# A macaron transformer block on eight cores: norm loop split and pipelined, first expert weights loaded earlier, softmax exponential over two key chunks

## What was changed

Three places are touched. In the FFN, the first expert's weights are issued ahead of the norm phase's barrier; the buffers of the norm are doubled and `emit_norm(tc + 1)` is emitted ahead of the transposes of chunk tc; and the gate's work stands in a loop of its own, for which the transposed chunk is read back from h_d. In attention's norm loop the normalised chunk is doubled in the same way. In attention's main loop a step handles two key chunks: the score tiles are 2 tiles of 1024 columns (one for each head) in place of 4 of 512, and one exponential covers 1024 columns.

```diff
         def ffn(inv):
+            load_w3(SW1, w1e_b, w1eT[0], guard=(PE, PE.n))
+            w1mark0 = load_w3(SW1, w1o_b, w1oT[0])
+            W.wait(G, SW2[0])
+            mk = sdma(SW2[0], G, w2_b[0]..., w2T[0, :, 0:512]...)
+            w2mark0 = (mk, 0)
             with ExitStack() as ph:
                 phase_barrier()
                 mt, at, r2 = stats_norm("ffn", tag, ph)
...
+                def emit_norm(tc):
+                    i = tc % 2
                     W.wait(V, AC)
+                    W.wait(V, DV, dv_tr[0])
+                    DV.inc(V.tensor_scalar(u_sb[i][:, :], xv[:, tc, :], ...))
+                    DV.inc(V.tensor_scalar(h1_sb[i][:, :], u_sb[i][:, :], ...))
+                    W.wait(G, DV, dv_h1)
+                    PL.inc(G.tensor_tensor(htm[i][:, :], h1_sb[i][:, :], nw_bc[:, :], ALU.mult))
+                    pl_h[tc] = PL.n
+                    DV.inc(V.scalar_tensor_tensor(xv[:, tc, :], u_sb[i][:, :], 0.5, xv[:, tc, :], ...))
+
+                emit_norm(0)
+                for tc in range(NTC):
+                    if tc + 1 < NTC:
+                        emit_norm(tc + 1)
+                    W.wait(T, PL, pl_h[tc])
                     for dc in range(NDC):
...
-                    W.wait(T, DV, dv_h)
+                def fetch_g(tc, bi):
+                    W.wait(Sy, PE, g_guard[bi])
+                    W.wait(Sy, SHD, shd_mark[tc])
+                    gdma[tc] = (sdma(SH[bi], Sy, gbuf[bi]..., h_d[:, :, tc * 128:(tc + 1) * 128]...), bi)
+
+                fetch_g(0, 0)
+                for tc in range(NTC):
+                    if tc + 1 < NTC:
+                        fetch_g(tc + 1, (tc + 1) % 2)
+                    scn_g, gi = gdma[tc]
+                    W.wait(T, SH[gi], scn_g)
+                    W.wait(T, AC)
                     for dc in range(NDC):
-                        T.matmul(p_lg[:, :], hs[:, dc * 128:(dc + 1) * 128], ...)
+                        T.matmul(p_lg[:, :], gbuf[gi][:, dc * 128:(dc + 1) * 128], ...)
...
-                fetch_w1(0)
-                fetch_w2(0, 0, 0)
+                w1mark[0] = w1mark0
+                w2mark[(0, 0)] = w2mark0
                 fetch_h(0, 0, 0)
...
         def attention():
+                def emit_u(tc):            # utm is doubled
+                    DV.inc(V.tensor_scalar(utm[tc % 2][:, :], xv[:, tc, :], ...))
+                emit_u(0)
                 for tc in range(NTC):
+                    if tc + 1 < NTC:
+                        emit_u(tc + 1)
...
-                p_sc = [... nc.psum_tensor(f"psc{i}", [128, 512], F32) for i in range(4)]
+                p_scw = [... nc.psum_tensor(f"pscw{i}", [128, 1024], F32) for i in range(2)]
...
+                        def emit_sc(hh, kp):
+                            bank = (2 * kp + hh) % 2
+                            W.wait(T, AC, <the exponential of (hh, kp - 1)>)
+                            for half in range(2):
+                                kc = 2 * kp + half
+                                ins = T.matmul(p_scw[bank][:, half * 512:(half + 1) * 512],
+                                               khh[hh][:, kc * 128:(kc + 1) * 128], qhh[hh], ...)
+                            PE.inc(ins)
+                        def emit_exp(hh, kp):
+                            slot = (2 * kp + hh) % 4
+                            AC.inc(Sc.activation(Ebuf[:, slot * 1024:(slot + 1) * 1024],
+                                                 p_scw[(2 * kp + hh) % 2][:, :], AF.Exp, ...))
...
-                        for kc in range(2):
-                            for hh in range(2):
-                                emit_sc(hh, kc)
-                                emit_exp(hh, kc)
+                        for hh in range(2):
+                            emit_sc(hh, 0)
+                            emit_exp(hh, 0)
                         emit_normalize()
-                        for kc in range(16):
-                            if kc + 2 < 16:
+                        for kp in range(8):
+                            if kp + 1 < 8:
                                 for hh in range(2):
-                                    emit_sc(hh, kc + 2)
-                                    emit_exp(hh, kc + 2)
-                            emit_pv(0, kc)
-                            emit_pv(1, kc)
+                                    emit_sc(hh, kp + 1)
+                                    emit_exp(hh, kp + 1)
+                            for half in range(2):
+                                emit_pv(0, 2 * kp + half)
+                                emit_pv(1, 2 * kp + half)
```

More of the change, by code:

```diff
@@ L258, in ffn @@
             tag = f"f{inv}"
+            load_w3(SW1, w1e_b, w1eT[0], guard=(PE, PE.n))
+            w1mark0 = load_w3(SW1, w1o_b, w1oT[0])
+            W.wait(G, SW2[0])
+            mk = sdma(SW2[0], G,
+                      w2_b[0][:, :].rearrange("p (i n) -> p i n", n=512),
+                      w2T[0, :, 0:512].rearrange("(i p) n -> p i n", p=128))
+            w2mark0 = (mk, 0)
             with ExitStack() as ph:
@@ L261, in ffn @@
                 mt, at, r2 = stats_norm("ffn", tag, ph)
-                u_sb = ph.enter_context(nc.sbuf_tensor(f"u{tag}", [128, D], F32))
-                h1_sb = ph.enter_context(nc.sbuf_tensor(f"h1{tag}", [128, D], F32))
-                htm = ph.enter_context(nc.sbuf_tensor(f"htm{tag}", [128, D], BF16))
+                u_sb = [ph.enter_context(nc.sbuf_tensor(f"u{tag}{i}", [128, D], F32))
+                        for i in range(2)]
+                h1_sb = [ph.enter_context(nc.sbuf_tensor(f"h1{tag}{i}", [128, D], F32))
+                         for i in range(2)]
+                htm = [ph.enter_context(nc.sbuf_tensor(f"htm{tag}{i}", [128, D], BF16))
+                       for i in range(2)]
+                gbuf = [ph.enter_context(nc.sbuf_tensor(f"gb2{tag}{i}", [128, D], BF16))
+                        for i in range(2)]
                 hstage = [ph.enter_context(nc.sbuf_tensor(f"hs{tag}{i}", [128, NDC * 128], BF16))
@@ L277, in ffn @@
                 sc_hd = [0, 0]
-                pe_gate = [0, 0]
                 dv_tr = [0, 0]
-                for tc in range(NTC):
-                    hs = hstage[tc % 2]
+                shd_mark = {}
+                pl_h = {}
+                def emit_norm(tc):
+                    i = tc % 2
                     W.wait(V, AC)
-                    DV.inc(V.tensor_scalar(u_sb[:, :], xv[:, tc, :], mt[:, tc:tc + 1],
+                    W.wait(V, DV, dv_tr[0])
+                    DV.inc(V.tensor_scalar(u_sb[i][:, :], xv[:, tc, :], mt[:, tc:tc + 1],
                                            at[:, tc:tc + 1], ALU.subtract, ALU.mult))
                     W.wait(V, DV)
-                    DV.inc(V.tensor_scalar(h1_sb[:, :], u_sb[:, :], r2[:, tc:tc + 1],
-                                           None, ALU.mult))
+                    DV.inc(V.tensor_scalar(h1_sb[i][:, :], u_sb[i][:, :],
+                                           r2[:, tc:tc + 1], None, ALU.mult))
                     dv_h1 = DV.n
                     W.wait(G, DV, dv_h1)
-                    PL.inc(G.tensor_tensor(htm[:, :], h1_sb[:, :], nw_bc[:, :], ALU.mult))
-                    pl_h = PL.n
-                    DV.inc(V.scalar_tensor_tensor(xv[:, tc, :], u_sb[:, :], 0.5,
+                    PL.inc(G.tensor_tensor(htm[i][:, :], h1_sb[i][:, :], nw_bc[:, :],
+                                           ALU.mult))
+                    pl_h[tc] = PL.n
+                    DV.inc(V.scalar_tensor_tensor(xv[:, tc, :], u_sb[i][:, :], 0.5,
                                                   xv[:, tc, :], ALU.mult, ALU.add))
-                    W.wait(T, PL, pl_h)
+                emit_norm(0)
+                for tc in range(NTC):
+                    if tc + 1 < NTC:
+                        emit_norm(tc + 1)
+                    i = tc % 2
+                    hs = hstage[i]
+                    W.wait(T, PL, pl_h[tc])
                     W.wait(T, WGC, wg0)
@@ L297, in ffn @@
                         pt = p_tr[dc % 2]
-                        if dc >= 2:
-                            W.wait(T, DV, dv_tr[dc % 2])
-                        PE.inc(T.transpose(pt[:, :], htm[:, dc * 128:(dc + 1) * 128],
+                        W.wait(T, DV, dv_tr[dc % 2])
+                        PE.inc(T.transpose(pt[:, :], htm[i][:, dc * 128:(dc + 1) * 128],
                                            idb_sb[:, :]))
                         W.wait(V, PE)
-                        W.wait(V, SHD, sc_hd[tc % 2])
-                        W.wait(V, PE, pe_gate[tc % 2])
+                        W.wait(V, SHD, sc_hd[i])
                         DV.inc(V.tensor_copy(hs[:, dc * 128:(dc + 1) * 128], pt[:, :]))
@@ L308, in ffn @@
                     W.wait(Sy, DV, dv_h)
-                    sc_hd[tc % 2] = sdma(
+                    sc_hd[i] = sdma(
                         SHD, Sy,
@@ L312, in ffn @@
                         hs[:, :].rearrange("p (dc f) -> p dc f", f=128))
```

(99 more changed lines are left out.)

## What the kernel has to compute

```python
def ffn(x, ...):                                   # x (8, 2048, 1024) f32
    h = x * rsqrt(mean(x * x) + eps) * norm_w
    logits = flat @ gate_w.T + gate_b              # 8 experts
    vals, idx = top_k(logits, 2); wts = softmax(vals)
    t1 = einsum('td,efd->tef', flat, mlp1_w) + mlp1_b     # f = 2 * 1024
    act = swiglu(t1)
    y = einsum('tei,edi->ted', act, mlp2_w) + mlp2_b
    return x + sum(take(y, idx) * wts)
def attn(x, ...):                                  # 16 heads of 64, rope on Q and K
    scores = einsum('bhqd,bhkd->bhqk', Q, K) / 8
    return einsum(softmax(scores), V) @ wo_w.T + wo_b

x = x + 0.5 * ffn(layernorm(x))
x = x + attn(layernorm(x))
x = x + 0.5 * ffn(layernorm(x))
```

## Where the time went without the edit

| | us |
|---|---|
| median of 2 runs (lowest to highest) | 5392.02 (5254.18 to 5529.85) |
| the profiled execution's own time | 5252.15 |
| its span on the slowest core | 5251.1 |
| norm phase of the first FFN, 43 to 273 us | 230 |
| main loop of attention with the output projection, 2426 to 3484 us | 1058 |
| norm phase of the second FFN, 3484 to 3714 us | 230 |

### Profiler output for the unedited kernel

The page is one execution under the profiler, slowest core; times in us unless marked ns, Lnnn a source line. Parts: engine busy times, 40 slices in busy tenths (PEclk is TensorE's granted clock), DMA queues, the critical chain, the costliest instruction groups (busy, mean ns, idle before and its releaser), DMA issues.

```text
span 5251.1 us, 50901 instructions; the slowest of 8 cores (5237.8 to 5251.1 us)
## 1 busy us (share of the span) xinstructions
PE 3942.7 (75%) x16284; PEld 1593.0 (30%) x16561; DVE 2442.9 (47%) x4103; ACT 1032.5 (20%) x1782; POOL 822.3 (16%) x630
## 2 busy tenths in 40 slices
PE   1269999999999625453777777742499999999997
PEld 0123444444444212120121111111234444444443
DVE  3443655565566535541222222244345556555654
ACT  0010110110011000003657475710001011111110
POOL 1221322222222000000000000002222223222311
PEclk9999999999999757776787778865699999999999
DMA  2033123303331156678222222100330331233132
GB/s 76 20 75 65 42 56 72 74 25 73 65 68 29 23 96 45 44 37 68 35 41 33 41 33 33 33 4 22 70 73 25 65 73 44 53 73 73 33 65 73
DMA packets 388322, 268.16 MB, mean 51 GB/s; under 512 B 221973, under 2 KB 345046, under 8 KB 388064
## 3 DMA queue, kind: packets, MB, share of 16 engines
q1 hardware_dynamic: 309680, 151.55, 16.4%
q0 software_dynamic: 78384, 113.33, 14.2%
HBM read 344.56 MB, written 33.62 MB: 72 GB/s over the span
## 4 chain that ended last, share of the span: by engine, by line
PE 66%; DVE 15%; DMA 6%; issue 5%; ACT 3%; POOL 2%; SPq 1%; DVEq 0%; ACTq 0%; POOLq 0%; another core or an unknown queue 0%
PE pm2f L496 18%; PE pt1ef L436 15%; PE pt1of L443 15%; PE ppv L892 5%; PE psc L872 4%; DVE rz L835 4%; POOL htmf L290 2%; DMA v_d<-vsb 2%; PE pm2f L502 1%; PE pgbf L422 1%; DMA kro_d<-kst 1%; DVE l1f L456 1%; ACT arena L882 1%; DMA arena<-w1eT 1%; DVE hsf L305 1%
## 5 line engine op out<-in xcount | busy, mean ns | idle before, releaser
L436 PE MATMUL pt1ef<-hbf,arena 128*128 128x512 bf16 x4020 | 965.2, 380 | 80.6 <-DMA arena<-w1oT 75.9
L496 PE MATMUL pm2f<-arena,acgf 128*128 128x512 bf16 x4014 | 925.9, 388 | 85.0 <-POOL acgf L477 65.6
L443 PE MATMUL pt1of<-hbf,arena 128*128 128x512 bf16 x4002 | 960.3, 380 | 5.0
L477 POOL TENSOR_TENSOR acgf<-pqf,gbcf 128x512 bf16<-128x512 f32 x512 | 650.2, 1270 | 1724.3 <-DVE pqf L471 1724.3
L507 DVE TENSOR_TENSOR x_sb<-pm2f,x_sb 128x512 f32<-128x512 f32 x512 | 354.2, 692 | 695.5 <-PE pm2f L496 545.1
L882 ACT ACTIVATE arena<-psc,bias_sb 128x512 bf16<-128x512 f32 x1024 | 610.9, 732 | 90.3 <-PE psc L872 89.8
L496 PEld LDWEIGHTS pm2f<-arena,acgf 128*128 128x128 bf16 x4096 | 400.8, 100 | 626.5 <-issue 182.5
L461 ACT ACTIVATE slf<-v0f 128x512 f32<-128x512 f32 x512 | 322.6, 630 | 1317.4 <-DVE v0f L452 1317.2
L436 PEld LDWEIGHTS pt1ef<-hbf,arena 128*128 128x128 bf16 x4096 | 396.3, 98 | 595.2 <-issue 128.5
L443 PEld LDWEIGHTS pt1of<-hbf,arena 128*128 128x128 bf16 x4096 | 401.7, 98 | 485.7 <-issue 4.4
L456 DVE TENSOR_SCALAR l1f<-pt1of,b1o_sb 128x512 f32<-128x512 f32 x512 | 384.5, 751 | 319.1 <-PE pt1of L443 319.1
(11 more groups left out here) (138 smaller groups left out, 1652.9 us busy)
## 6 DMA issues: line engine op xcount, KB each, us to landing
hbf<-h_d SPq DMA_DIRECT2D x64, 1024.0 KB, 5.3
arena<-w1eT POOLq DMA_DIRECT2D x16, 2048.0 KB, 21.6
arena<-w1oT POOLq DMA_DIRECT2D x16, 2048.0 KB, 15.5
arena<-w2T POOLq DMA_DIRECT2D x32, 1024.0 KB, 11.4
vbq<-v_d SPq DMA_DIRECT2D x32, 520.0 KB, 7.7
arena<-kro_d SPq DMA_DIRECT2D x32, 512.0 KB, 3.9
x_sb<-x SPq DMA_DIRECT2D x1, 8192.0 KB
h_d<-hsf SPq DMA_DIRECT2D x32, 256.0 KB, 2.5
```

Source lines behind the costliest of these rows:

```text
L436: ins = T.matmul(p_t1e[bk][:, :], w1e_b[:, dc * D + ic * 128: dc * D + (ic + 1) * 128], hbuf[hb][:, dc * 512:(dc + 1) * 512], start=(dc == ...
L443: ins = T.matmul(p_t1o[bk][:, :], w1o_b[:, dc * D + ic * 128: dc * D + (ic + 1) * 128], hbuf[hb][:, dc * 512:(dc + 1) * 512], start=(dc == ...
L477: PL.inc(G.tensor_tensor(acgv[:, ic, tt * 512:(tt + 1) * 512], pp[bk][:, :], gbc[:, :], ALU.mult))
L496: ins = T.matmul(pm[:, :], acgv[:, ic, tc * 128:(tc + 1) * 128], w2_b[wb][:, ic * 512:(ic + 1) * 512], start=(ic == 0), stop=(ic == NDC - ...
```

## Timing with the edit

The kernel now needs 1.8% less time.

The changed kernel takes 5156.97 us (median of 11 runs), against 5253.37 us (median of 10) for the kernel before. Some executions of both kernels were slower, 5338 us and more, in the changed kernel with the cores of one die at a lower granted clock, and the ratios in this document are over the others alone. The ratio is 0.9815 with a 95% interval of 0.9803 to 0.9827: 1.85% faster, some 97 us. The profiled execution took 5155.0 us.

What follows compares the result with a forecast made beforehand. The prediction took a serial chain per chunk to bound the norm phase, and ScalarE (full clock) or PE (lower clock) attention. Sum: 5254 - 89 + 11 + 11 + 15 = 5202, so about 5200 us, 5135 to 5262 in 8 of 10 cases.

Steps and rivals of the forecast that it cites:

- the likeliest case: Whole kernel: time within 2% of the kernel before, chance 0.77.
- the forecast's terms: FFN norm phases: 89 us gained from the hidden wait, 11 us and 11 us lost to exposed loads of h.
- 32 x 2.78 = 89 us: FFN norm phases: issuing the next chunk's norm first hides VectorE's 2.78 us wait per chunk, 89 us gained.
- The early weight loads brought nothing: FFN, first barrier: it waits for the weights too, so the 75.9 us wait only moves to the norm's front.
- the gate's first reads: Gate's separate loop: its first fetch of h is exposed, about 5.3 us in each FFN, 11 us lost.
- the first MLP loads of h: Behind each FFN's second barrier: first load of h, until now under the weights, is exposed, 2 x 5.3 us lost.
- the step that failed: Attention's main loop: joined exponentials against lost overlap of score matmuls, about 15 us worse in all.
- 55 us gained by joining two exponentials: Attention at the full clock, ScalarE pacing: 512 joined pairs, two thirds of them so paced, save some 55 us.
- the term of 72 us: Attention at the lower clock, PE pacing: lost overlap of score matmuls, an estimated 2.5 steps in 32 blocks, 72 us.
- up to 0.9 us more: Attention at the lower clock: each step of two key chunks loses up to 0.9 us.
- the bound of 0.17: Attention's exponentials: joining two saves at most a fixed part, 0.17 us by the tiniest copy.
- The case that the forecast feared most: Attention: PE stays at the lower clock, all 256 steps lose 0.9 us, 230 in all; time about 5360 us.

## Looking back

### Why the prediction was right, and where a step of it failed

The time, 5157 us, lies in the forecast range of 5135 to 5262 us, and the likeliest case, a gain of under 2%, came true. The forecast gain of about 54 us was 97, though. For the two FFN norm phases the forecast's terms come to 67 us, and 70 were measured. What is missing is attention: its main loop was forecast 15 us longer and came out 19 shorter, and its norm loop, 10 us shorter, had no term. So the range held because it was wide enough for an error of some 43 us.

**The main cause: the transposes no longer wait for GpSimd.** In the FFN norm phase the kernel issues the next chunk's norm ahead of this chunk's transposes. The GpSimd product of 3.19 us then runs beside VectorE's copies of the chunk ahead, and VectorE's wait of 2.78 us per chunk is gone. The forecast put this at 32 x 2.78 = 89 us. With this order alone undone and all else kept, the kernel took 5258 us on a chip where the kernel before takes 5267, a ratio of 0.9987 in place of 0.9815, so the order is worth 90 us; a chunk's norm, transposes and copies took 8.25 us instead of 5.27. The step was right in mechanism and size. The measured 97 us are these 90, 19 of attention's main loop and 10 of its norm loop, less some 18 us by which the FFN norm phases of that run, with the separate gate loop and the early loads but without the order, were longer than before; the four come to 101.

**The early weight loads brought nothing, as forecast.** They are issued ahead of a barrier that waits for every semaphore, theirs included, so TensorE's 75.9 us of waiting ahead of the MLP became VectorE's wait ahead of the statistics (121.8 us, of which the kernel before had 43). With the loads put back behind the norm phase the kernel stood at 0.9797 of the kernel before, no worse than 0.9815. With the loads early and the first barrier not waiting for them it fell to 0.9660 (5090 us on a chip where the kernel before takes 5269), another 81 us: the barrier is what kept the gain away.

**The two new loads of h.** The forecast set 11 us for the gate's first reads, 5.3 us each by the nearest load, and 11 us for the first MLP loads of h, now uncovered. The first measured 3.75 and 3.63 us, so 7 in all and a little over-sized, being a quarter of that load's bytes; the second 6.63 and 5.39, 12 in all. With the weights loaded late again, which covers the second loads, the stretches up to the MLP became 12 us shorter.

**Attention: the step that failed.** The forecast weighed 55 us gained by joining two exponentials against 72 us lost because "a head's two score matmuls follow each other, where neighbours of two heads overlapped". The main loop alone, put into the kernel before, gained 19 us (a ratio of 0.9964).

- The overlap is not lost, so the term of 72 us had nothing under it. The forecast saw two score matmuls of two heads, neighbours in the program, take 0.61 us where two value matmuls took 1.06, and concluded that in another order they would not overlap. Where all four score matmuls of a step are ready, at the head of a block, they take the same time in the old order (heads A, B, A, B) and in the new (A, A, B, B). Kernel before, two steps of one key chunk at the lower clock, then the head of a block:

```profile
2701.81 0.61 PE L872 MATMUL psc<-arena 64*128 64x512 bf16 x2
...
2704.88 0.61 PE L872 MATMUL psc<-arena 64*128 64x512 bf16 x2
...
2718.59 0.38 PE L892 MATMUL ppv<-arena,vbq 128*65 128x512 bf16 x1 [0.20 <-ACT arena L882]
...
2718.90 0.60 PE L872 MATMUL psc<-arena 64*128 64x512 bf16 x4
...
2719.38 2.42 ACT L882 ACTIVATE arena<-psc,bias_sb 128x512 bf16<-128x512 f32 x4 [0.94 <-PE psc L872]
```

Changed kernel, the head of a block:

```profile
2669.88 0.81 PE L947 MATMUL ppv<-arena,vbq 128*65 128x512 bf16 x3 [0.22 <-ACT arena L936]
...
2670.62 0.61 PE L925 MATMUL pscw<-arena 64*128 64x512 bf16 x4
...
2671.32 2.12 ACT L936 ACTIVATE arena<-pscw,bias_sb 128x1024 bf16<-128x1024 f32 x2 [1.58 <-PE pscw L925]
```

- Four score matmuls take 0.60 and 0.61 us. At the lower clock (a granted clock of 0.50 in both stretches) two key chunks, which are four score and four value matmuls, took 3.07 us in the kernel before (2704.88 - 2701.81) and take 3.06 in the changed kernel, where the forecast had up to 0.9 us more. The Trainium skill, TensorEngine Tiling (Array Packing), section Key Properties, says that different tiles can execute weight loads and matmuls in parallel; the trace agrees, also with two matmuls of one head in a row: the four score matmuls, each on half of the array's rows, take 0.61 us, and three value matmuls on all rows 0.81. Which of the four pair up in the array the trace doesn't show.
- The joined exponential takes 1.03 us (4.13 / 4) against 2 x 0.585, so 0.14 us are saved in each pair; the bound of 0.17 held. With the exponentials cut in two again and the new order kept, the main loop took 1077 us in place of 1038.5, and the kernel 34 us more. So the pairs are worth 34 to 38 us, not 55. Part of the saving turns into idle time: at the full clock ScalarE stands 0.34 us in every two steps of the changed kernel, so a step takes 2.23 us where ScalarE alone would need 2.06. With one score tile for each head TensorE can't refill it until its exponential is done; that this is the reason is read from the trace and the program, since more score tiles weren't tried.
- There is a cost of the new order, but another one, for which the forecast had no term. With the exponentials cut in two the loop is 19 us longer than in the kernel before (1077 against 1057.6; 16 as means over eight cores), although ScalarE runs there through 23 exponentials without a gap (13.69 us). A block is one pair of heads in one query tile, and the cost stands at its head: from the last exponential of one block to the first of the next ScalarE idles 0.94 us in the kernel before, and 1.58 us in the new order, with joined and with cut exponentials alike (means over all such places). In between stand one value matmul in the old order and three in the new, and then two score matmuls for the first exponential in place of one. There are 28 such places (7 in each of 4 query tiles), and 28 x 0.64 = 18 us. That the rest of the block nets to about nothing is a difference, not a measurement.

The case that the forecast feared most, TensorE kept at the lower clock through attention, did not come: the granted clock in the main loop averaged 0.80, against 0.78 before.

**What the sum left out.** Attention's own norm loop became 9.7 us shorter (88.2 to 78.5), which the forecast didn't price. The order of issue with the doubled buffer is all that was changed there, and with attention's main loop alone changed it still took 88 us; it wasn't undone by itself.

### What to carry to other kernels

Where a short chain over several engines repeats, issue the next item's head ahead of this item's tail, and size the gain by the idle time ahead of the engine that runs both: 89 us were forecast, 90 measured. A load issued ahead of a barrier is early only if the barrier doesn't wait for it, so look at which wait ends last on the far side. An overlap seen between neighbours in the program doesn't show that it hangs on their order: price its loss from nothing upwards, and look for a place in the trace where more than two such matmuls are ready at once. When a loop's steps are made larger, look also at what now stands between the last item of one round and the first of the next.

### What the runs showed of the hardware that was not expected

The same VectorE operation, a tensor_scalar over 128 x 1024 f32 elements, takes 0.81 us in most chunks and 2.83 us where it is issued while the GpSimd product runs. That happens once in each FFN, where two norms are issued in a row at the head of the loop, and it does so on all eight cores; in the kernel before, and with the order of issue alone undone, none of the 32 took over 0.82 us. Timeline of the changed kernel:

```profile
105.61 0.81 DVE L298 TENSOR_SCALAR uf<-x_sb,mf,af 128x1024 f32<-128x1024 f32 x1 [0.72 <-ACT r2f L254]
...
107.44 3.18 POOL L305 TENSOR_TENSOR htmf<-h1f,nw_bc 128x1024 bf16<-128x1024 f32 x1 [46.96 <-DVE h1f L301]
108.34 2.83 DVE L298 TENSOR_SCALAR uf<-x_sb,mf,af 128x1024 f32<-128x1024 f32 x1
```

VectorE lost the time and GpSimd didn't: its product took 3.18 us, as elsewhere, and the VectorE operation ended 0.55 us after it. In the other chunks the product runs beside copies out of PSUM (0.35 us the pair), which keep their time. The Trainium skill, GPSIMD Engine Reference, section Specifications, says that GpSimd shares its SBUF interfaces with VectorE, with contention for VectorE instructions in a 2-port performance mode or with two SBUF inputs; the trace agrees that there is contention, 2.83 against 0.81 us, but doesn't show in which mode this operation ran. The operation with two SBUF inputs that updates x, issued 0.23 us ahead of the product, took 1.22 us in all 32 chunks; no run has it without the product. So the order of the change, which lets the product fall on the copies and not on the next norm, avoids this for 30 of 32 chunks.
